# Input of the next batch loaded ahead in both layers, and expert projections in 512-column slabs

**Trace summary.** The page is one execution under the profiler, slowest core; times in us unless marked ns, Lnnn a source line. Parts: engine busy times, 40 slices in busy tenths (PEclk is TensorE's granted clock), DMA queues, the critical chain, the costliest instruction groups (busy, mean ns, idle before and its releaser), DMA issues. The chain is left out here.

```text
span 4539.0 us, 41121 instructions
## 1 busy us (share of the span) xinstructions
PE 3604.6 (79%) x13936; PEld 2128.6 (47%) x13936; DVE 3368.0 (74%) x5059; ACT 1314.2 (29%) x2104; POOL 1807.7 (40%) x874
## 2 busy tenths in 40 slices
PE   5799779877987799787778677777867786777778
PEld 2687559665966497632223322223322233222234
DVE  4686458545864486459998679996699986799955
ACT  3102210222022202244332254331543322433310
POOL 1101210030103000307996039992089960399910
PEclk9899889888988998888999889998999998899989
DMA  3000200020002000205664126552056631266620
GB/s 125 1 1 1 75 1 1 1 75 1 1 1 75 1 1 1 70 22 190 210 207 144 48 90 214 207 209 75 6 201 211 208 130 48 98 212 208 208 83 21
DMA packets 159199, 417.65 MB, mean 92 GB/s; under 512 B 21873, under 2 KB 59121, under 8 KB 158721
## 3 DMA queue, kind: packets, MB, share of 16 engines
q1 hardware_dynamic: 158978, 414.84, 27.1%
HBM read 388.01 MB, written 26.78 MB: 91 GB/s over the span
## 5 line engine op out<-in xcount | busy, mean ns | idle before, releaser
L1354 POOL TENSOR_TENSOR hc<-h,c_sb 128x1024 f32<-128x1024 f32 x344 | 806.3, 2353 | 639.1 <-DMA c_sb<-bc_rows 567.5
L1282 PE MATMUL PS<-hc,ident 128*128 128x512 f32 x1376 | 713.5, 644 | 92.2 <-POOL hc L1354 78.6
L1323 ACT ACTIVATE da<-dt,a_neg 128x1024 f32<-128x1024 f32 x384 | 437.7, 1141 | 501.5 <-DVE h L1379 501.5
L1265 PE MATMUL PS<-bc,pick 128*128 128x512 bf16 x768 | 250.0, 412 | 291.1 <-DVE h L1379 260.0
L1362 DVE TENSOR_TENSOR PS<-dtu,PS 128x1024 f32<-128x1024 f32 x384 | 468.4, 1221 | 5.4 <-PE PS L1265 5.4
L1282 PEld LDWEIGHTS PS<-hc,ident 128*128 128x128 f32 x1376 | 258.3, 201 | 428.8 <-POOL hc L1354 207.2
L1379 DVE TENSOR_TENSOR_SCAN h<-da,state,PS 128x1024 f32<-128x1024 f32 x192 | 447.4, 2357 | 0.0
L1379 DVE TENSOR_TENSOR_SCAN h<-da,PS 128x1024 f32<-128x1024 f32 x192 | 432.6, 2277 | 0.0
L100 POOL TENSOR_TENSOR ln_rstd<-ln_var,eps_pow 128x4 f32<-128x4 f32 x65 | 71.5, 1105 | 848.9 <-DVE ln_var L93 848.9
L1354 POOL TENSOR_TENSOR tok<-h,c_sb 128x1024 f32<-128x1024 f32 x168 | 395.2, 2352 | 33.7 <-DVE h L1379 23.2
L1282 PE MATMUL PS<-tok,ident 128*128 128x512 f32 x672 | 343.2, 635 | 43.9 <-POOL tok L1354 38.2
(11 more groups left out here) (250 smaller groups left out, 6610.9 us busy)
## 6 DMA issues: line engine op xcount, KB each, us to landing
c_sb<-bc_rows SPq DMA_DIRECT2D x512, 512.0 KB, 4.2
bu<-bc_rows SPq DMA_DIRECT2D x64, 512.0 KB, 5.3
tok<-bc_rows SPq DMA_DIRECT2D x64, 512.0 KB, 5.5
xT<-in_xT SPq DMA_DIRECT2D x16, 512.0 KB, 7.1
tok<-in_x SPq DMA_DIRECT2D x4, 2048.0 KB, 14.0
x_after_layer<-tok SPq DMA_DIRECT2D x16, 512.0 KB, 3.0
xT_after_layer<-xT SPq DMA_DIRECT2D x16, 512.0 KB, 3.5
x2T<-xT_after_layer SPq DMA_DIRECT2D x16, 512.0 KB, 6.5
```

Of the source, the lines that this page charges most:

```text
L1265: op = pe.matmul(bank(at + j), pick[:, row, :], bc3[:, half * HALF + j * CHUNK:half * HALF + (j + 1) * CHUNK], start=True, stop=True)
L1282: op = pe.matmul(bank(Y + j), ident[:, :], hc_at[v % 3][:, j * CHUNK:(j + 1) * CHUNK], start=(n == 0), stop=(n == N - 1))
L1323: act.activation(decay_at(v), dt[:, m, at], ACT.Exp, scale=a_neg[:, n:n + 1]).then_inc(dr, 1)
L1354: pool.tensor_tensor(hc_at[v % 3], h[:, v % 3, :], c_sb[:, v % 3, :], ALU.mult).then_inc(hr, 1)
```

**Old kernel.**

| what | value |
|---|---|
| time, median of 3 runs | 4537.68 us (4534.97 to 4539.7) |
| the profiled execution | 4540.89 us, span 4539.0 us |
| busy over the span | PE 79%, PEld 47%, DVE 74%, ACT 29%, POOL 40% |
| window 250 to 276 us, inside the first batch's expert projections | PE 26.00, PEld 25.89, DVE 23.21, ACT 2.25, POOL 2.83 us busy, PEclk 1.00, DMA share 0.01 |
| expert projections' matmuls (line 658) | 3 x 1024; PE idle before them 46.4 us in all |
| load of a chunk of `xT`, issue to landing | 512 KB, median 7.1 us (x16) |
| load of `tok`, issue to landing | 2048 KB, median 14.0 us (x4) |

**Reference program.**

```python
# layer 0, first branch: a projection to four parts, then a convolution over the sequence
qkvg = x @ Wqkvg.T + bqkvg
...
x = layernorm(x + output @ Wout.T + bout)
# layer 0, second branch: 16 experts of q, k, v (64 wide each), weighed per token, one attention
rw = _gating(hidden_states, sim_matrix, gates)                 # [b, t, 16]
q = jnp.einsum('bte,bted->btd', rw, jnp.einsum('btc,ecd->bted', hidden_states, q_proj))
k = jnp.einsum('bte,bted->btd', rw, jnp.einsum('btc,ecd->bted', hidden_states, k_proj))
v = jnp.einsum('bte,bted->btd', rw, jnp.einsum('btc,ecd->bted', hidden_states, v_proj))
attn = ...                                                     # causal softmax(q k) v
x = layernorm(x + jnp.einsum('bted,edc->btc', attn[:, :, None, :] * rw[..., None], o_proj))
# layer 1, first branch: a state-space scan (512 channels x 16 states), gated
xz = x @ W_in
x_in, z = jnp.split(xz, 2, axis=-1)
...                                                            # conv, silu, scan
x = layernorm(x + (y * silu(z)) @ W_out)
# layer 1, second branch: 8 experts of a small MLP for the first 512 tokens, then a layer norm
```

**Modification.** The transposed input of layer 0 has one tile for the whole layer: the first batch's is loaded in the setup, the next batch's during the attention stage (the last batch loads batch 0 again), and the mix stage writes its transposed output to a tile of its own. The same is done in layer 1: batch 3's input is loaded in the layer's setup, the next one's in chunks during the last stage of a batch, as the gate projection has read each chunk. In the expert projections a tile's 3072 columns are six slabs of 512, one per bank, instead of eight pairs of 384; ScalarE writes the first four experts of a tile into the accumulators, which are doubled, and VectorE adds the other twelve.

```diff
+        xT = tile(L, "xT", [P, KC, SEQ])
...
+                    sp.dma_start(xT[:, :, :], t["xT"][0].rearrange("(k p) n -> p k n", p=P)).then_inc(big, 16)
...
-                    act.wait_ge(big, 16 * 5)
+                    act.wait_ge(big, 16 * 6)
                     act.activation(wmoh[0][:, :, :], wmoh_in[:, :, :], ACT.Copy).then_inc(hi_ready, 1)
...
-            for n in range(CHUNKS):
-                at = slice(n * CHUNK, (n + 1) * CHUNK)
-                sp.dma_start(xT[:, :, at], t["xT"][b].rearrange("(k p) n -> p k n", p=P)[:, :, at])\
-                  .then_inc(x_in[n], 16)
             sp.dma_start(tok[:, :, :], t["x"][b].rearrange("(i p) d -> p i d", p=P)).then_inc(sem("tok_in"), 16)
...
-                if c == 0:
-                    pe.wait_ge(x_in[n], 16)
...
-        acc = tile(g, "acc", [P, 4, QKV])
+        acc = tile(g, "acc", [P, 2, 4, QKV])
         acc2 = tile(g, "acc2", [P, 2, QKV])
         qk = tile(g, "qk", [P, 2, 2, 2, EHD])
         xhi, xlo = (tile(g, n, [P, 2, KC, P], F32R) for n in ("xhi", "xlo"))
-        pairs = EXPERTS // 2
-        pr, pu, qr, qt, qc, ql, hi, lo = (sem(n) for n in (
-            "pair_ready", "pair_used", "qk_ready", "qk_tr", "qk_hi_ready", "qk_lo_ready", "x_hi_ready", "x_lo_ready"))
+
+
+        SLABS = EXPERTS * QKV // CHUNK
+        pr, pa, pu, au, qr, qt, qc, ql, hi, lo = (sem(n) for n in (
+            "slab_ready", "weighed_by_act", "slab_used", "acc_used", "qk_ready", "qk_tr", "qk_hi_ready", "qk_lo_ready",
+            "x_hi_ready", "x_lo_ready"))
+
+        def expert_slab(e):
+            return ((e + 1) * QKV - 1) // CHUNK
+
+        def expert(e):
+            return bank(0, SLABS)[:, e * QKV:(e + 1) * QKV]
...
-                        pool.wait_ge(pr, pairs * (i - 1))
+                        pool.wait_ge(pr, SLABS * (i - 1))
...
-                    for j in range(pairs):
-                        n = i * pairs + j
-                        if n >= 6:
-                            pe.wait_ge(pu, n - 5)
+                    for j in range(SLABS):
+                        if i and j < 2:
+                            pe.wait_ge(pa, 4 * (i - 1) + 3 + j)
+                        if i and j:
+                            pe.wait_ge(pu, (SLABS - 1) * (i - 1) + j)
                         for q, (x, part, k) in enumerate(passes):
-                            last = pe.matmul(bank(n % 6)[:, 0:2 * QKV], x[:, i % 2, k, :],
-                                             wmoh[part][:, k, 2 * j * QKV:(2 * j + 2) * QKV],
+                            last = pe.matmul(bank(j), x[:, i % 2, k, :],
+                                             wmoh[part][:, k, j * CHUNK:(j + 1) * CHUNK],
                                              start=(q == 0), stop=(q == len(passes) - 1))
                         last.then_inc(pr, 1)
...
-                    for e in range(EXPERTS):
-                        n = i * pairs + e // 2
-                        if e % 2 == 0:
-                            dve.wait_ge(pr, n + 1)
+                    for e in range(4, EXPERTS):
+                        if e == 4 or expert_slab(e) > expert_slab(e - 1):
+                            dve.wait_ge(pr, SLABS * i + expert_slab(e) + 1)
+                        if e == 4:
+                            dve.wait_ge(pa, 4 * i + 4)
                         if e % 4 == 0:
                             dve.drain()
-                        src = bank(n % 6)[:, (e % 2) * QKV:(e % 2 + 1) * QKV]
-                        if e < 4:
-                            op = dve.tensor_scalar(acc[:, e, :], src, rw[:, i, e:e + 1], None, ALU.mult)
-                        else:
-                            op = dve.scalar_tensor_tensor(acc[:, e % 4, :], src, rw[:, i, e:e + 1], acc[:, e % 4, :],
-                                                          ALU.mult, ALU.add)
-                        if e % 2:
-                            op.then_inc(pu, 1)
-                    dve.drain()
-                    dve.tensor_tensor(acc2[:, :, :], acc[:, 0:2, :], acc[:, 2:4, :], ALU.add)
+                        op = dve.scalar_tensor_tensor(acc[:, i % 2, e % 4, :], expert(e), rw[:, i, e:e + 1],
+                                                      acc[:, i % 2, e % 4, :], ALU.mult, ALU.add)
+                        done = (e + 1) * QKV // CHUNK - e * QKV // CHUNK
+                        if done:
+                            op.then_inc(pu, done)
+                    dve.drain()
+                    dve.tensor_tensor(acc2[:, :, :], acc[:, i % 2, 0:2, :], acc[:, i % 2, 2:4, :], ALU.add).then_inc(au, 1)
...
                 def round_x(i):
                     if i >= 2:
-                        act.wait_ge(pr, pairs * (i - 1))
+                        act.wait_ge(pr, SLABS * (i - 1))
                     act.activation(xhi[:, i % 2, :, :], xT[:, :, i * P:(i + 1) * P], ACT.Copy).then_inc(hi, 1)
-                round_x(0)
-                round_x(1)
-                for i in range(TILES):
-                    if i + 2 < TILES:
-                        round_x(i + 2)
+                def weigh(i):
+                    if i >= 2:
+                        act.wait_ge(au, i - 1)
+                    for e in range(4):
+                        if e in (0, 2):
+                            act.wait_ge(pr, SLABS * i + expert_slab(e) + 1)
+                        act.activation(acc[:, i % 2, e, :], expert(e), ACT.Copy, scale=rw[:, i, e:e + 1]).then_inc(pa, 1)
+
+                def round_qk(i):
                     act.wait_ge(qt, i + 1)
                     act.activation(q_parts[:, i * P:(i + 1) * P], bank(6 + i % 2)[:, 0:P], ACT.Copy)
                     act.activation(k_hi2[:, i * P:(i + 1) * P], bank(6 + i % 2)[:, P:2 * P], ACT.Copy)\
                        .then_inc(qc, 1)
+
+                round_x(0)
+                round_x(1)
+                for i in range(TILES):
+                    weigh(i)
+                    if i + 2 < TILES:
+                        round_x(i + 2)
+                    if i:
+                        round_qk(i - 1)
+                round_qk(TILES - 1)
...
+            @block.sync
+            def _(sp):
+
+                sp.dma_start(xT[:, :, :], t["xT"][(b + 1) % BATCH].rearrange("(k p) n -> p k n", p=P))\
+                  .then_inc(sem("next_xT"), 16)
+                sp.wait_ge(sem("next_xT"), 16)
...
+    heads.close()
     with ExitStack() as g:
+        x2T = tile(g, "x2T_out", [P, KC, SEQ])
...
-        ln2 = layer_norm("ln2", g, tok, xT)
+        ln2 = layer_norm("ln2", g, tok, x2T)
...
-                                 xT[:, :, rows]).then_inc(st, 16)
+                                 x2T[:, :, rows]).then_inc(st, 16)
...
+            xT = tile(W, "x2T", [P, KC, SEQ])
...
+                    sp.dma_start(xT[:, :, :], x2T_dram[BATCH - 1].rearrange("(k p) n -> p k n", p=P))\
+                      .then_inc(sem("first_x2T"), 16)
+                    sp.wait_ge(sem("first_x2T"), 16)
...
-    xT = tile(s, "x2T", [P, KC, SEQ])
...
-                for n in range(CHUNKS):
-                    at = slice(n * CHUNK, (n + 1) * CHUNK)
-                    sp.dma_start(xT[:, :, at], x2T_dram[b].rearrange("(k p) n -> p k n", p=P)[:, :, at])\
-                      .then_inc(x_in[n], 16)
                 sp.dma_start(tok[:, 0:LATE, :], x2_dram[b].rearrange("(i p) d -> p i d", p=P)[:, 0:LATE, :])\
...
-                        if m == 0:
-                            pe.wait_ge(x_in[n], 16)
...
+                for n in range(CHUNKS):
+                    at = slice(n * CHUNK, (n + 1) * CHUNK)
+                    sp.wait_ge(pr, 2 * n + 2)
+                    sp.dma_start(xT[:, :, at],
+                                 x2T_dram[(b + BATCH - 1) % BATCH].rearrange("(k p) n -> p k n", p=P)[:, :, at])\
+                      .then_inc(sem("next_x2T"), 16)
                 for g in range(TILES // 4):
                     sp.wait_ge(ln4.done, g + 1)
                     sp.dma_start(out[b][4 * g * P:4 * (g + 1) * P, :].rearrange("(i p) d -> p i d", p=P),
                                  tok[:, 4 * g:4 * g + 4, :]).then_inc(st, 16)
+                sp.wait_ge(sem("next_x2T"), 16 * CHUNKS)
```

More of the change, by code:

```diff
@@ L213, in _ @@
                     sp.wait_ge(tl, 16)
-                    sp.wait_ge(big, 16 * 5)
+                    sp.wait_ge(big, 16 * 6)
                 @block.gpsimd
@@ L343, in layer0 @@
         tok = tile(L, "tok", [P, TILES, D])
-        xT = tile(L, "xT", [P, KC, SEQ])
         with nc.Fori(0, BATCH) as b:
@@ L349, in layer0 @@
             with ExitStack() as s:
-                head_mixture(nc, b, s, tile, sem, bank, ident, half_pow, tok, xT, wmoh, wo, simn, gate_sig, causal,
+                head_mixture(nc, t, b, s, tile, sem, bank, ident, half_pow, tok, xT, wmoh, wo, simn, gate_sig, causal,
                              ident_bf,
@@ L368, in wave_branch @@
     proj, feat, used = sem("proj_ready"), sem("feat_ready"), sem("proj_used")
-    x_in = [sem(f"x_loaded{n}") for n in range(CHUNKS)]
```

(13 more changed lines are left out.)

**Outcome.** Run time went down by 1.0%.

The kernel takes 4491.43 us (median of 4 runs, 4488.45 to 4494.44) against 4538.69 us for the kernel before beside it: the ratio is 0.9897, 95% interval 0.988 to 0.9914.

A forecast was written before the change was run, and what follows sets the result against it. The prediction took TensorE to set the pace in layer 0's expert projections, with loads standing at batch entries. Its sum, -25 - 6 + 1.5 + 3 + 1 = -25.5 us, gave 4512 us, range 4497 to 4524 us.

The forecast's parts named there:

- the loads at the entry: Entry of the three later batches in each layer: 4.1 and 4.3 us waits for input go, 25 us less.
- Slabs of 512 columns: Layer 0's expert projections: 8.3 us a tile against 8.4 us, times 64 tiles, 6 us less.
- the longer end of the stage: After a batch's last slab VectorE has three experts left instead of two: 0.4 us times four, 1.5 us more.
- estimate of 230 ns: Expert projections: time of a 512-column matmul, from the line through 256 and 384 columns; at 250 ns, 40 us lost.
- ScalarE's four experts: Layer 0's expert projections: moving four of sixteen weighings to ScalarE takes nothing off the path, as TensorE sets the pace.
- The first batches: First batch of each layer: input joins the setup loads, 3 us more in layer 0, 1 us more in layer 1.
- The price of 7 us for 2 MB: Layer 0's setup: 2 MB more delay the weight split some 7 us, of which the entry gives 4 back.

**Why the prediction was wrong.**

**The main cause, which the prediction did not have.** The kernel took 4491.4 us for 4538.7, 47 us less where 25.5 were forecast, and 27.1 us of that lie in layer 0's input projection stage, for which the sum had no term. The prediction took the loads for a matter of TensorE's first matmul, and left out GpSimd and VectorE behind it. In the kernel before, the tokens came last in the queue, and GpSimd's bias add over all of them (9.20 us) began just as VectorE did its work on the first features. In the second batch a VectorE instruction of 0.69 us was held until 0.54 us after the add and took 9.14 us. TensorE, which waited for a bank that the next VectorE instruction frees, stood for 7.60 us, and its next 4.2 us ran at a granted clock of 0.50, 2.1 us more. With the transposed input already there the tokens are loaded first, most of the add runs while VectorE is idle, and it overlaps VectorE's first instruction by 1.8 us. The input projection stage fell from 74.5 to 66.3 us in the second batch, and by 27.1 us in all four. With the add alone held back until the first features were ready, the new kernel took 4515.7 us instead of 4491.4, 20 us below its own kernel before instead of 47, and nothing of the 27.1 us was left; so 24 to 27 us of the 47 are the add's place. With the add left out of the kernel before, and nothing else changed, 39 us went. The Trainium skill has a rule for this ("SBUF — State Buffer", "Who interferes with whom"): a VectorE instruction with two SBUF inputs contends with a GpSimd instruction that reads SBUF, and the port pair that they share is an exclusive lock. The traces agree: with the add held back, the VectorE instruction begun 0.04 us ahead of the add finished in 0.69 us, the next waited for the add's end and took 9.31 us, and ScalarE was not held.

**The step of the sum that failed: the loads at the entry.** The prediction took the 4.1 and 4.3 us between a batch's first load and its first matmul as a wait for data that goes, 25 us over six entries; the six entries gave 6.7 us. In layer 0's second batch the first matmul still comes 3.7 us after the block's first DMA issue (500.30 and 503.99 us), with no load to wait for; the profile gives "issue" as the reason for the 9.34 us idle. So the load had hidden something else that takes nearly as long, and the wait for data was worth 0.4 us there, 0.9 and 0.8 us in the two batches behind. Another 1.1 us came since the block itself begins sooner after the last store (4.86 us instead of 5.96). Together that is 1.5 us (1.7 and 0.8 us at the next two entries), not 4.1. Layer 1 is alike, in the second batch:

```profile
2504.80 0.39 SPq L1062 DMA_DIRECT2D tok<-x_after_layer  x1
...
2507.99 7.50 PE L1083 MATMUL PS<-x2T,w_in 128*128 128x512 f32 x11 [21.61 <-issue]
```

3.2 us stay of 4.3, and the three entries there came 1.0, 0.3 and 1.4 us sooner, counted from the gate projection of the batch before. Yet a batch is 3.4 us shorter (617.8 for 621.2 us), in the kernel with layer 1's loading alone too, which was 9.7 us faster. In the second batch of that kernel 0.7 us lie at the entry and 2.5 us behind the first matmul, up to the first scan (133.3 us before, 130.8 with the loading ahead). For 32 us behind the first matmul the kernel with the loading ahead gains nothing (it is 0.4 us later); the gain comes behind that, where the granted clock is twice at its lower level. The two stretches of it, before and with the loading ahead:

```profile
2576.97:2587.21 10.24, 5.91 (x7) 1.25 (x8) 9.03 (x8) 2.60 (x4) 0.00 (x0) 0.50 0.00 0
2621.35:2628.17 6.82, 6.14 (x8) 2.53 (x9) 2.90 (x3) 5.60 (x5) 0.00 (x0) 0.50 0.00 0
```

```profile
2576.17:2583.00 6.83, 2.88 (x4) 0.71 (x5) 6.53 (x7) 2.21 (x4) 0.00 (x0) 0.50 0.00 0
2620.55:2623.96 3.41, 3.41 (x5) 1.33 (x4) 1.10 (x1) 3.36 (x4) 0.00 (x0) 0.50 0.00 0
```

Each became 3.4 us shorter, in all three later batches. By these rows the larger part of what layer 1 gained is clock and not loading, and the prediction had no term for it. That the earlier entry brings the shorter stretches is not shown.

A possible reason for the 3.7 us of the entry is in the Trainium skill ("Runtime: NRT & Kernel Launch", "Instruction fetch mechanics"): a taken branch to code outside the two pages that the sequencer holds forces a fetch by DMA before execution goes on. No run here tests this. What the trace shows beside it: the first batch, which no loop jump precedes, starts its first matmul at 43.67 us, 0.11 us before the block's first DMA issue; and in the second batch ScalarE's table load, for which the profile shows no wait either, comes 2.4 us after that issue (2.6 us before the change).

**Slabs of 512 columns.** The prediction had 6 us less for 36 matmuls of 512 columns a tile instead of 48 of 384, and 1.5 us more for the longer end of the stage. Its estimate of 230 ns for a matmul of 512 columns, from the line through 256 and 384 columns, was right:

```profile
682.50 0.62 PE L663 MATMUL PS<-wmoh_lo,xhi 128*128 128x512 f32 x2
...
682.96 0.63 PE L663 MATMUL PS<-wmoh_hi,xlo 128*128 128x512 f32 x2
```

Two take 0.46 us; the median distance over a stage is 232 ns, 36 of them 8.35 us a tile against 8.38 us for 48 of 384 columns. With the expert change alone the projection stages fell by 5.3 us in all, from first to last matmul, and their exits grew by 1.5 us: both terms were right. In the kernel with all changes it was 2.2 us and 2.0 us; in two of its four batches the stage began with 5.8 and 6.2 us at half clock, where the second batch before had 3.1.

Yet the expert change alone made the kernel 11.5 us faster. The slabs without ScalarE's part brought the same within the intervals (ratios to the kernel before 0.9974 and 0.9972; by the medians 14 us and 11.5). The difference to the forecast stands in the attention behind: in its first 24 us the mean granted clock was 0.66 instead of 0.53 (1 is 2.4 GHz, 0.5 is 1.2 GHz), and 79 matmuls ran instead of 69. Ahead of it, from the last matmul of the projections to the first of the attention, TensorE had been busy for 0.6 of 5.0 us, and before the change for 0.6 of 4.7 us, and the clock fell in either kernel. It came back after 23.9 us before (327.6 to 351.5 us) and after 17.1 us with the expert change (325.7 to 342.7 us). In every attention stage of all these runs the time goes with that stretch: 16.4 to 17.1 us of half clock inside the stage stand beside 94.4 to 94.7 us, 17.7 us beside 95.0, 21.3 us beside 96.2, 22.2 to 22.6 us beside 96.6 to 96.8. The prediction had no term for a stage whose code is not changed. Why the low clock lasts less long is open: in the kernel with all changes the attention took 94.5, 96.2, 95.0 and 94.6 us in its four batches, against 96.6 to 96.8 before, and with layer 0's loading alone, where the projections are as before, one of four took 94.7.

**ScalarE's four experts.** The prediction took them as off the path, since TensorE sets the pace there, and so it is: 4524.0 us with them and 4524.5 us without, although VectorE's busy time in the stage falls.

**The first batches.** The prediction had 3 us and 1 us lost, since the first input of each layer joins the setup loads. Layer 0's weight split waits for the longer load, and starts 5 us later:

```profile
29.12 5.32 ACT L249 ACTIVATE wmoh_hi<-wmoh_in 128x6144 fp32r<-128x6144 f32 x1 [12.86 <-DMA xT<-in_xT]
```

24.11 us before, 29.12 now, while the first matmul starts at 43.67 instead of 43.11 us: 0.6 us lost. The price of 7 us for 2 MB was too high, since it was taken from the 14 us that the tokens needed while sharing the queues; 5.0 us came, and the first batch's wait of 4.3 us for its input, which was a real one, went. Layer 1's first batch gained 1.2 us at the entry.

**The sum.** The forecast was 25 us less at the entries, 6 less in the projections, 1.5 more at their exits, 3 and 1 more in the first batches. By the traces: the entries of layer 0 and the one into layer 1 -5.2, 1.2 of it the latter, and layer 1's batches -11.8, of which 2.7 are entries; the projections with their exits -0.2; the setup +0.5; and, not in the sum, -27.1 for the input projection stage, -6.5 for the attention, and +4.0 for the rest, of which the last block has 3.6: it is the same code at a granted clock of 0.92 instead of 0.94. The parts measured one by one (layer 0's loading 23 us, the expert change 11.5, layer 1's loading 9.7) sum to 44 of the 47 us.

**What to carry to other kernels.**

Where GpSimd works on SBUF, look at what VectorE does at that moment: an instruction whose duration is ten times its usual one, ending just behind a GpSimd instruction, is a wait, though it counts as busy, and its cost falls on whoever waits for it, here with 2 us more for the clock that TensorE lost in the wait. Moving a load can be worth more for what it lets run early than for what waited for it, so follow every reader of every transfer that shifts. Where a matmul waits for a load right behind a jump, look for a second reason of the same length before taking the wait off the sum; here 0.3 to 1.7 us an entry came of the 4.1 to 4.3.

**What the runs showed of the hardware that was not expected.**

GpSimd's add of 8.8 to 9.3 us held a VectorE instruction with two inputs in SBUF until about 0.55 us after its end (0.54, 0.55 and 0.54 us in the batches shown, and as much in the others), in full and not by sharing; one that VectorE had begun first was not held, and then the add took 9.34 us instead of 8.85. At full clock an fp32r matmul adds 118 to 120, 174.5 and 232 ns for 256, 384 and 512 columns, so going from 384 to 512 saves hardly anything by itself. And a stage that wasn't touched took 2.2 us less per batch, by the granted clock alone, when the stage ahead of it was cut otherwise: its stretch at 1.2 GHz lasted 17.1 us instead of 23.9.
